# A message-passing layer on one core: pieces, copies, scatters and GpSimd shares of a tile in a new order, zeroing issued by SyncE

**Trace summary.** How to read it: one execution, slowest core, us unless ns; L and a number is a source line. 1 busy time by engine, 2 the same in 40 slices (tenths; PEclk the granted TensorE clock), 3 DMA queues, 4 the chain that set the end, 5 groups by cost and what they waited for, 6 DMA issues and landing times.

```text
span 3425.9 us, 56340 instructions
## 1 busy us (share of the span) xinstructions
PE 2890.2 (84%) x19845; PEld 1086.8 (32%) x19845; DVE 2843.0 (83%) x2310; ACT 1123.4 (33%) x2757; POOL 2477.9 (72%) x1866
## 2 busy tenths in 40 slices
PE   1699898898988989989889898888998988995664
PEld 0233232332333323233233232332333333332664
DVE  0688888898888888889888898888898988985877
ACT  1233232333233323333233332332333323321667
POOL 2577787787787778778777887877887877873222
PEclk9799999999999999999999999999999999998777
DMA  9978878888787887788877888777788887887997
GB/s 294 306 176 175 183 168 174 179 180 189 162 183 170 181 186 169 171 187 178 186 165 172 190 178 176 171 172 174 174 179 187 178 185 166 183 183 241 343 348 246
DMA packets 191151, 668.74 MB, mean 195 GB/s; under 512 B 32896, under 2 KB 96384, under 8 KB 140800
## 3 DMA queue, kind: packets, MB, share of 16 engines
q1 hardware_dynamic: 111136, 555.73, 68.7%
q0 software_dynamic: 47040, 48.21, 8.1%
q10 hardware_dynamic: 32928, 64.23, 5.0%
HBM read 523.53 MB, written 86.70 MB: 178 GB/s over the span
## 4 chain that ended last, share of the span: by engine, by line
POOL 31%; issue 25%; PE 22%; DMA 15%; ACTq 3%; ACT 2%; DVE 1%; POOLq 1%; SPq 0%; DVEq 0%
DMA acc<-UL,sidx 14%; POOL arena L455 9%; POOL arena L445 7%; PE banks L885 6%; PE banks L907 5%; PE banks L870 4%; ACTq L602 3%; PE banks L966 3%; POOL prior L464 2%; POOL front L393 2%; POOL front L391 2%; POOL arena L457 2%; POOL acc L436 2%; POOL front L405 1%; POOL SX L409 1%
## 5 line engine op out<-in xcount | busy, mean ns | idle before, releaser
L783 DVE TENSOR_TENSOR arena<-banks,RX 128x3072 f32<-128x3072 f32 x392 | 1312.4, 3348 | 30.5 <-PE banks L871 30.5
L774 DVE TENSOR_TENSOR arena<-banks,RX 128x1024 f32<-128x1024 f32 x588 | 716.9, 1219 | 456.1 <-PE banks L863 382.1
L885 PE MATMUL banks<-arena,weights 128*32 128x512 f32 x6272 | 771.8, 611 | 0.0
L907 PE MATMUL banks<-arena,sum 128*32 128x512 f32 x4704 | 746.3, 594 | 27.8 <-POOL arena L457 25.5
L760 DVE TENSOR_TENSOR arena<-banks,arena 128x1024 f32<-128x1024 f32 (+1 forms) x392 | 684.6, 1747 | 0.0
L436 POOL DMA_INDIRECT acc<-UL,sidx x196 | 316.8, 1616 | 430.9 <-DMA acc<-UL,sidx 203.4
L913 PE MATMUL banks<-arena,weights 128*32 128x512 f32 x1176 | 554.9, 594 | 0.0
L455 POOL TENSOR_TENSOR arena<-arena 128x1024 f32<-128x1024 f32 x196 | 521.6, 2661 | 17.0 <-DVE arena L774 16.8
L445 POOL TENSOR_TENSOR arena<-RX,arena 128x1024 f32<-128x1024 f32 x196 | 493.2, 2527 | 0.7
L457 POOL TENSOR_TENSOR arena<-arena 128x1024 f32<-128x1024 f32 x196 | 465.4, 2375 | 15.4
L870 PE MATMUL banks<-RX,weights 64*128 64x512 f32 x784 | 460.6, 669 | 5.2 <-DVE arena L783 5.1
(11 more groups left out here) (92 smaller groups left out, 3105.2 us busy)
## 6 DMA issues: line engine op xcount, KB each, us to landing
arena<-xs SPq DMA_DIRECT2D x784, 512.0 KB, 6.4
RX<-RX SPq DMA_DIRECT2D x294, 192.0 KB
acc<-zeros ACTq DMA_DIRECT2D x49, 640.0 KB
arena<-acc SPq DMA_DIRECT2D x49, 640.0 KB, 6.9
out_dram<-arena ACTq DMA_DIRECT2D x49, 640.0 KB, 6.7
rows<-srcT_dram SPq DMA_DIRECT2D x49, 256.0 KB, 5.8
arena<-xT_dram SPq DMA_DIRECT2D x18, 512.0 KB, 6.8
front<-xT_dram SPq DMA_DIRECT2D x15, 512.0 KB, 7.4
```

Source lines behind the costliest of these rows:

```text
L774: dve.tensor_tensor(out, p_banks[:, :, 0:T], by, ALU.mult).then_inc(p_made, 1)
L783: dve.tensor_tensor(ZZ[:, h, :, :].rearrange("p (n k) e -> p n k e", n=2), z_banks[:, :, 0:T].rearrange("p n (k e) -> p n k e", k=1) .to_b ...
L885: last = pe.matmul(acc0[32 * q:32 * q + 32, 0:T], W000[:, 4 * s + i, o:o + 32], PA[:, s % 4, i, :], start=(s == 0 and half == 0), stop=False)
L907: last = pe.matmul(acc1[32 * k:32 * k + 32, 0:T], sum4[:, 28 - 4 * s:60 - 4 * s], ZZ[:, s % 2, 3 * n + k, :], start=(s == 0 and n == 0), s ...
```

**Timings so far.**

| | us |
|---|---|
| time, median of 3 runs (lowest, highest) | 3425.78 (3421.69, 3441.05) |
| the profiled execution: its own time, its span | 3427.72, 3425.9 |
| busy: PE, DVE, GpSimd (POOL), ACT | 2890.2, 2843.0, 2477.9, 1123.4 |
| first sx piece of a tile on PE, 23 tiles apart | 299.61 and 1658.59, 59.1 a tile |
| chain that ended last: POOL, issue, PE, DMA | 31%, 25%, 22%, 15% |

**Reference program.**

```python
xj0, xj1 = _split(node_features[col])          # gather by dst
m0, m1 = _tp(xj0, xj1, e0, e1, wm000, wm011, wm101, wm110)
d0, d1 = _lin(xj0, xj1, lm0, lm1)
msgs = _merge(m0 + d0, m1 + d1)
agg = jax.ops.segment_sum(msgs, row, num_segments=N)
a0, a1 = _split(agg)
x0, x1 = _split(node_features)
u0, u1 = _tp(x0, x1, a0, a1, wu000, wu011, wu101, wu110)
ud0, ud1 = _lin(x0, x1, lu0, lu1)
return node_features + _merge(u0 + ud0, u1 + ud1)
...
x = _layernorm(x + _L0_gnn_ref(x, edge_index, edge_attr_4, node_vec1, ...), axis=-1)
```

**Change tried.** AUX_AT gives the pieces other places. GpSimd's shares are of steps 1, 2, 3 and 5 (0, 1, 3, 5 before). Scatter 0 of a tile comes after gather 0, the others move back by one place, and scatter 3 goes to the start of the next tile, ahead of rest_x. On TensorE the last contraction of the tile before comes first in a tile. ACT reads the prior sums (repeats 2) at the start of the next tile. The 49 zeroings are issued by SyncE: 16 ahead of tile 0, 16 in tile 0, 17 in tile 1, between the copies; in the prologue ACT issues the replicate copies.

```diff
@@ -23,7 +23,7 @@
 NC = 32
 NG = 12
 NP = 3 * S // 2
-SHARED = (0, 1, 3, 5)
+SHARED = (1, 2, 3, 5)
 NSH = len(SHARED)
 KF = 608
 FRONT_PAD = 64
@@ -68,10 +68,10 @@
     }
 
 
-AUX_AT = {(0, 0): "xt", (0, 2): "sx0", (0, 3): "ul0",
-          (1, 0): "ul1", (1, 1): "ud0", (1, 2): "sx1", (1, 3): "ud1",
-          (2, 0): "sx2", (2, 1): "ft0", (2, 2): "xr", (2, 3): "ft1", (2, 4): "ft2",
-          (3, 0): "a1", (3, 1): "ft3", (3, 2): "ft4", (3, 3): "a0"}
+AUX_AT = {(0, 0): "xt", (0, 1): "sx0", (0, 3): "ul0", (0, 4): "ul1",
+          (1, 0): "ud0", (1, 1): "sx1", (1, 3): "ud1", (1, 4): "sx2",
+          (2, 0): "ft0", (2, 1): "xr", (2, 3): "ft1", (2, 4): "ft2",
+          (3, 0): "a1", (3, 1): "ft3", (3, 3): "ft4", (3, 4): "a0"}
 NEEDS = {"xr": "sx2", "a1": "ft2", "a0": "ft4",
          "ud0": "ul0", "ud1": "ul1"}
 ORDER = [AUX_AT[at] for at in sorted(AUX_AT)]
@@ -259,6 +259,13 @@
                 return FRONT.index("a0") + 1
             return t * NAUX + (2 * NFRONT - 2 * NAUX + ORDER.index("a0") + 1)
 
+        def replicate(engine, first, other, pos, name, done):
+
+            engine.wait_ge(aux_evac, pos.after(name))
+            for w in range(1, 4):
+                engine.dma_start(RX[32 * w:32 * w + 32, other, first:first + 3, :], RX[0:32, other, first:first + 3, :]
+                                 ).then_inc(done, 16)
+
         block = ctx.enter_context(nc.Block())
 
         @block.sync
@@ -286,22 +293,20 @@
                 sp.wait_ge(aux_evac, pos.after("xt"))
                 sp.dma_start(xs[F0 * (1 - par):F0 * (1 - par) + F0, :], XT[64:128, 1 - par, :]).then_inc(xs_in, 16)
 
-            def copy_x0(t, s, par):
-
-                for h in range(2):
+            def copy_x0(t, s, par, halves=(0, 1)):
+
+                for h in halves:
                     u = F0 * par + 8 * s + 4 * h
                     sp.dma_start(PA[64 * h:64 * h + 64, s % 4, :, :].rearrange("p i e -> p (i e)"),
                                  xs[u:u + 4, :].rearrange("(a i) e -> a (i e)", a=1).to_broadcast((64, 4 * T))
                                  ).then_inc(pa_in[s % 4], 16)
 
-            def replicate(first, other, pos, name, done):
-
-                sp.wait_ge(aux_evac, pos.after(name))
-                for w in range(1, 4):
-                    sp.dma_start(RX[32 * w:32 * w + 32, other, first:first + 3, :], RX[0:32, other, first:first + 3, :]
-                                 ).then_inc(done, 16)
-
-            def body(t, par, front):
+            def zero(n):
+
+                sp.dma_start(acc[n * TN:(n + 1) * TN, :].rearrange("(p a r) c -> p a (r c)", p=P, r=2),
+                             zeros[:, :, :].to_broadcast((P, JN // 2, 2 * C))).then_inc(acc_zeroed, 16)
+
+            def body(t, par, front, zeroed=None):
                 pos = body_pos(t, not (isinstance(t, int) and t == 0), front)
                 if front:
                     keep_x0(t, par, pos)
@@ -313,24 +318,32 @@
                     if s < 4:
                         copy_x0(t, s + 4, par)
                     elif front:
-                        copy_x0(t + 1, s - 4, 1 - par)
+                        copy_x0(t + 1, s - 4, 1 - par, (0,))
                         if s == 4:
-                            replicate(1, 1 - par, pos, "xr", x1_in)
+                            replicate(sp, 1, 1 - par, pos, "xr", x1_in)
                         elif s == 5:
-                            replicate(4, 1 - par, pos, "a1", a1_in)
+                            replicate(sp, 4, 1 - par, pos, "a1", a1_in)
+                        copy_x0(t + 1, s - 4, 1 - par, (1,))
+                    for n in range(zeroed[s], zeroed[s + 1]) if zeroed else ():
+                        zero(n)
 
             load_rows(0, first=True)
             pro = prologue_pos()
+            sp.wait_ge(zeros_made, 1)
+            for n in range(10):
+                zero(n)
             keep_x0(-1, 1, pro)
             sp.wait_ge(xs_in, 16)
             for s in range(4):
                 copy_x0(0, s, 0)
-            replicate(1, 0, pro, "xr", x1_in)
-            replicate(4, 0, pro, "a1", a1_in)
-            body(0, 0, True)
-            with sp.Fori(0, (TILES - 3) // 2) as i:
-                body(2 * i + 1, 1, True)
-                body(2 * i + 2, 0, True)
+            for n in range(10, 16):
+                zero(n)
+            body(0, 0, True, range(16, 34, 2))
+            body(1, 1, True, (32, 35, 38, 41, 45, 49, 49, 49, 49))
+            body(2, 0, True)
+            with sp.Fori(0, (TILES - 5) // 2) as i:
+                body(2 * i + 3, 1, True)
+                body(2 * i + 4, 0, True)
             body(TILES - 2, 1, True)
             body(TILES - 1, 0, False)
 
@@ -426,8 +439,9 @@
                 pool.tensor_tensor(F[:, :, 512:KF].rearrange("p j (k u) -> p j k u", k=3), xj1,
                                    a4[:, :, 0:3, :].to_broadcast((P, J, 3, F1)), ALU.mult).then_inc(feat_pool, 1)
 
-            def scatter(b, j, pos, first=False):
-                pool.wait_ge(aux_evac, pos.after(f"ud{j // 2}"))
+            def scatter(b, j, pos=None, first=False):
+                if pos:
+                    pool.wait_ge(aux_evac, pos.after(f"ud{j // 2}"))
                 pool.wait_ge(sidx_made, b + 1)
                 pool.wait_ge(acc_zeroed, 16 * NT)
                 if not (first and j == 0):
@@ -470,36 +484,38 @@
                 first = isinstance(t, int) and t == 1
                 f, b, fresh = t + 1, t - 1, not back
                 gathers = front and not (isinstance(t, int) and t + 2 >= TILES)
+                if back and not first:
+                    scatter(t - 2, 3)
                 if front:
                     rest_x(f, 0)
                     rest_x(f, 1)
-                share(t, 0, par)
                 share(t, 1, par)
                 add_components(t, 0, fresh)
                 if front:
                     features(f, pos)
-                if back:
-                    scatter(b, 0, pos, first)
+                share(t, 2, par)
                 share(t, 3, par)
                 add_components(t, 1, fresh)
                 if gathers:
                     gather_start(t + 2, pos)
                     gather(0)
-                if back:
-                    scatter(b, 1, pos)
+                if back and not first:
+                    scatter(b, 0, pos)
                 if gathers:
                     gather(1)
                 share(t, 5, par)
                 add_components(t, 2, fresh)
                 if back:
-                    scatter(b, 2, pos)
+                    scatter(b, 0 if first else 1, pos, first)
                 if gathers:
                     gather(2)
                     gather(3)
                 if back:
-                    scatter(b, 3, pos)
+                    scatter(b, 1 if first else 2, pos)
                 mark_prior(t)
                 add_components(t, 3, fresh)
+                if first:
+                    scatter(b, 2, pos)
 
             gather_start(0)
             for j in range(J):
@@ -512,11 +528,14 @@
                 gather(j)
             pool.wait_ge(consts_in, NCONST)
             body(0, 0, False, True)
-            with pool.Fori(0, (TILES - 3) // 2) as i:
-                body(2 * i + 1, 1, True, True)
-                body(2 * i + 2, 0, True, True)
+            body(1, 1, True, True)
+            body(2, 0, True, True)
+            with pool.Fori(0, (TILES - 5) // 2) as i:
+                body(2 * i + 3, 1, True, True)
+                body(2 * i + 4, 0, True, True)
             body(TILES - 2, 1, True, True)
             body(TILES - 1, 0, True, False)
+            scatter(TILES - 2, 3)
             tail = tail_pos()
             for j in range(J):
                 scatter(TILES - 1, j, tail)
@@ -596,11 +615,6 @@
                 for k in range(3):
                     last = act.activation(RX[0:32, other, first + k, :], ps[32 * k:32 * k + 32, 0:T], copy)
                 last.then_inc(aux_evac, 1)
-
-            def zero(n):
-
-                act.dma_start(acc[n * TN:(n + 1) * TN, :].rearrange("(p a r) c -> p a (r c)", p=P, r=2),
-                              zeros[:, :, :].to_broadcast((P, JN // 2, 2 * C))).then_inc(acc_zeroed, 16)
 
             def piece(name, t, par, pos, first=False):
                 n = int(name[-1]) if name[-1].isdigit() else 0
@@ -667,19 +681,20 @@
             def body(t, par, back, front):
                 pos = body_pos(t, back, front)
                 first = isinstance(t, int) and t == 1
-                zeroing = isinstance(t, int) and t == 0
                 if front:
                     load_attr(t + 1)
                     split_x(t + 1, 0)
+                if back:
+                    repeats(t - 1, 2)
                 for m in range(S // 2):
                     for point in range(5):
+                        if back and (m, point) == (0, 1):
+                            acc_out(t - 1)
                         name = AUX_AT.get((m, point))
```

(37 more changed lines are left out.)

**Estimate beforehand.** The prediction took GpSimd to set the length of a tile. Steady tiles added about 23 us and the start took off 33 us, together minus 10 us: 3415 us, expected range 3365 to 3485 us.

**After the run.** The kernel now needs 4.3% less time.

The changed kernel takes 3291.72 us (median of 4 runs, 3275.09 to 3332.65) against 3433.41 us before. The ratio, 0.9574 with a 95% interval of 0.9509 to 0.9638, is of the runs in the fast state and leaves the one of 3332.65 us out as slow. Faster by 4.3%; the forecast was 3415 us, with 3365 as its lower bound. The profiled execution of the changed kernel is that slowest one, 1.2% above the median, so its rows show less of the gain than the times do.

The account below looks back on a forecast made before the run.

Parts of the forecast that it names:

- the time from one scatter to the next: On GpSimd, two scatters in a row stand 11.58 us apart, set against 7.65 us until mark_prior and add_components 3 end.
- the wait behind two gather pairs: On GpSimd in steady tiles, this wait for a landing stays, only now as that of scatter 2 for scatter 1.
- a new one of 3.7 us: On GpSimd, scatter 3, now behind mark_prior and add_components 3, gets a new wait of some 3.7 us a tile.
- a tile would grow by 0.5 us: Sum for steady tiles: minus 3.2 us and a new 3.7 us, plus 0.5 us a tile, about plus 23 us over 47 tiles.
- the wait for UL: GpSimd's wait at scatter 0 for ACT's UL goes as scatter 0 moves behind the first gather: minus 3.2 us a tile.
- The start: Zeroing leaves ACT's queue, tile 0 begins tens of us earlier, tiles 0 and 1 grow: minus 33 us in all.

**Why the forecast was wrong.**

**The main cause.** The main cause is the new order of the four scatters, which alone gives more than the whole change. Each scatter (an indirect DMA that GpSimd issues) waits until the one before it has landed. Before, scatter 3 waited so at the end of a tile, 203.4 us over the run, and behind it stood GpSimd's last partial sums of the tile, for which TensorE waited in turn, 56.9 us. With nothing but scatter 3 moved behind those sums, to the start of the next tile, the kernel took 3260 us against 3436, 5.2% less; GpSimd's wait for the scatter ahead fell to 18.6 us and TensorE's wait for the sums was gone. With the new order of all four scatters alone it took 3243 us, 5.6% less, where the whole change gave 4.3%. A tile at full TensorE clock went from 60.5 to 58.0 and 57.6 us. Only 2 and 1 of 43 tiles then ran below the full clock, where 20 had in the kernel before, at 63.3 us; in 16 of the 19 stretches of lower clock there, the longest wait of TensorE just ahead was the one for these sums.

**The step that failed: the time from one scatter to the next was taken as fixed.** The forecast read 11.58 us between two scatters in one tile and carried it to every pair: the wait behind two gather pairs would stay, and a new one of 3.7 us would come behind mark_prior and the last sums, so that a tile would grow by 0.5 us. (Its two figures, 11.58 and 7.65 us, differ by 3.9.) But the 11.58 us came from one place: that scatter was issued into the longest burst of SyncE's copies and landed after 10.5 us, while scatters 0 and 1 of the same tile landed after 3.6 and 4.1. In the changed kernel the scatter ahead of the two gather pairs lands after 6.4 us, which its work covers: the wait there fell from 164.0 us in 43 tiles to 6.2. The new wait behind mark_prior and the sums did come, at 118.8 us in these tiles, 2.8 us a tile. So of waits for a landing these tiles lost 157.8 us in one place and gained 118.8 in another, where the forecast lost nothing and gained 3.7 us in each tile, 159 us. With the wait for UL gone too, the tile shrank by 2.0 us (61.8 to 59.8 in the profiled executions) instead of growing by 0.5. The forecast also priced GpSimd's waits alone: that the sums behind scatter 3 hold up TensorE, and its clock, had no term. (The 59.1 us a tile in the table ahead of the forecast is a miscount; its two times are 22 tiles apart, which gives 61.8.)

**Right, but worth less than it seems: the wait for UL goes.** GpSimd's wait for UL, the rows to be scattered, fell from 158.3 to 8.1 us. Yet with scatter 3 alone moved it was 191.1 us and the kernel still gained 5.2%; with the new order of all four, where it was 8.0 us, the gain was 5.6%. So most of the gain does not need it to go.

**The start: right in kind, too large.** The forecast took 33 us for the zeroing's move, tile 0 starting tens of us earlier and tiles 0 and 1 growing. In the traces GpSimd's first work in the body of tile 0 starts at 51.2 us instead of 106.5, but that of the third tile only at 222.9 instead of 234.4, 11.5 us earlier: the second tile took 111.9 us instead of 66.8. GpSimd's first scatter there shows why:

```profile
195.98 1.62 POOL L450 DMA_INDIRECT acc<-UL,sidx  x1 [31.46 <-DMA acc<-zeros]
```

It waits 31.5 us for the last zeroings, which SyncE issues between the copies of that same tile. With the zeroing put back on ACT the ratio was 0.9583 against 0.9574: the whole move is too small to measure in the time.

**Not foreseen: another part of the change costs time.** The new places of the pieces put sx0, the first piece for which TensorE needs SX, ahead of work that TensorE could do meanwhile. GpSimd makes SX, and it now issues scatter 3 first, with its wait of 2.8 us. TensorE waits at sx0 144.5 us in all (55.7 before), up to 7.4 us at once, and behind such waits the granted clock is near a half for some us: 24 of 43 tiles were not at full clock, at 61.1 us against 58.1. With the old places put back in the changed kernel it took 3211 us, 2.4% less than the changed one; the wait was 31.8 us, and 41 of 43 tiles were at full clock, at 57.3 us. A short wait at sx0 is not enough, though: with the replicate copies put behind both halves of the copies of x0 it was 29.3 us, but TensorE waited for VectorE instead, 24 tiles were still below the full clock, and the time didn't change (3279 us).

**What stays open.** With the scatters in their old order the rest of the change still gave 2.6% (3343 us). There the wait for UL was 77.8 us, half of what it was before, which the earlier ul and ud pieces would explain; that they are the cause was not tried alone. The parts overlap, and no sum of their single gains is the whole. GpSimd's new shares, TensorE's new start of a tile and ACT's later reading of the prior sums were not tried alone. And why a scatter lands early or late is read from packet averages only.

**What to carry to other kernels.**

A wait for a DMA's landing is not a constant to be moved about. Before pricing a new place, read from the trace what the other queues send in the microseconds after it, how long the same kind of DMA takes at its other places in the tile, and who waits for the work that stands behind the wait. Of a chain of DMAs that must land one after another, carry the last one into the next round, so that it holds up nothing that another engine needs at the end of this one; here one moved issue gave 5.2%. When work is put in front of an engine's source, look also at whoever waits for that source: in one tile of the changed kernel, a wait of TensorE of 2.23 us was followed by 5.7 us at 0.52 of the full clock and 6 us at 0.89. By an estimate from these windows that is another 3.4 us of full-clock time lost (5.7 x 0.48 + 6.0 x 0.11).

**What was not expected of the hardware.**

An indirect DMA of 128 rows, 640 bytes each, took from 3.6 to 10.5 us to land (medians), by when in the tile it was issued. In the kernel before, while SyncE's queue kept the DMA engines full, hardly a packet of GpSimd's queue was seen, up to 7 us after the issue. The Trainium skill, "DMA: Bandwidth & Descriptors", section "Queues, rings and completion order", says that each DMA engine takes turns between its queue rows, a packet at a time; the averages here look more like a queue that waits for a gap. No run here shows whether the turn-taking or the making of the descriptors causes that.

One pause of TensorE of 2.23 us was followed by 5.7 us at 0.52 of the full clock and 6 us at 0.89, where one of 0.52 us left it at 1.00. The Trainium skill, "TensorE: Matmul & The Clock Gate", section "Part 1: The HAM clock gate (the "warmup" mystery)", lists two states, 1.2 and 2.4 GHz; the trace agrees, with a granted clock of 0.52 just after the long pause and of 1.00 just ahead of it.
